# Two attention layers with gated heads on one core: where stores, inversions and output products stand

### What is the reference?

```python
def _L0_attn_ref(x, Wq, bq, Wk, bk, Wv, bv, Wo, bo):      # 16 heads of 8
    ...
    w = jnp.einsum('bshd,bzhd->bhsz', q, k)
    w = w / jnp.sqrt(jnp.float32(DV))
    w = jax.nn.softmax(w, axis=-1)
    vw = jnp.einsum('bhsz,bzhd->bshd', w, v)
    ...
    out = vw @ Wo.T + bo
    return out

def _L0_ffn_ref(x, Wq, ..., query_embedding):             # 16 heads of 8, 1 shared, top 3 of 15 routed
    ...
    q_norm = q / jnp.linalg.norm(q, axis=-1, keepdims=True)
    q_scaled = (q_norm + query_embedding[None]) * jax.nn.softplus(temperature)[None]
    attn = jnp.einsum('bhqd,bhkd->bhqk', q_scaled, k) / math.sqrt(hd)
    attn = jax.nn.softmax(attn, axis=-1)
    h = jnp.einsum('bhqk,bhkd->bhqd', attn, v)
    ...
    out = h * masked_gates.sum(axis=-1, keepdims=True)
    return out @ Wp.T + bp

x = L0_attn_x                                             # (2, 1024, 128), float32
x = x + _L0_attn_ref(_layernorm(x, axis=-1), ...)
x = x + _L0_ffn_ref(_layernorm(x, axis=-1), ...)
```

### What does the change do?

Of the six clock-holding matmuls ahead of the first pair, two stay. The load of a segment's denominators is issued ahead of the loads of its sums, and the inversion runs at step index 5 in place of 6. The extras of a boundary move by one step, the last (`r`, 1) by two. On GpSimd the K parts of a layer-2 segment are stored as soon as they are there; the q parts are stored after the load of the running segment's last pair has landed. In the first two pairs the turn stands after two of its step's score tiles instead of ahead of them.

```diff
-        for s, kind, n in ((2, "y", 0), (3, "y", 1), (8, "t", 0), (9, "t", 1), (10, "q", 0), (11, "q", 1),
-                           (13, "n", 0), (14, "k", 0), (16, "k", 1), (18, "v", 0), (19, "v", 1),
-                           (21, "r", 0), (24, "r", 1)):
+        for s, kind, n in ((3, "y", 0), (4, "y", 1), (9, "t", 0), (10, "t", 1), (11, "q", 0), (12, "q", 1),
+                           (14, "n", 0), (16, "k", 0), (17, "k", 1), (19, "v", 0), (20, "v", 1),
+                           (22, "r", 0), (26, "r", 1)):
...
-SUMS_STEP, SUMS_AT = 6, [PAIRS, 2 * PAIRS, 3 * PAIRS]
+SUMS_STEP, SUMS_AT = 5, [PAIRS, 2 * PAIRS, 3 * PAIRS]
...
+def turn_at(p, s, j):
+
+    return s == TURN_STEP and j == (2 if p in FIRST_STEPS else 0) and p + 1 < ALL_PAIRS
...
             for qt in range(FIRST_AHEAD):
                 for hh, kh in ((0, 0), (0, 1), (1, 0), (1, 1)):
                     maxima(1, qt, hh, kh)
-                keep_clock()
-            for _ in range(3):
-                keep_clock()
+                if qt + 1 < FIRST_AHEAD:
+                    keep_clock()
...
                 nc.gpsimd.tensor_tensor(KB[:, 0, :], KR[:, :], KB[:, 1, :], ALU.subtract).then_inc(k_third, 1)
+                pool.wait_ge(k_third, g + 1)
+                store(g, False)
                 dve_taken(pool, "r", g, 1)
...
                 pool.wait_ge(q_third, g + 1)
+                before = PAIRS * g - 1
+                pool.wait_ge(ld_st[before % BUFS], 64 * (before // BUFS + 1))
+                store(g, True)
...
                 wait(pool, on_ready, e)
+                heads = slice(H * e, H * (e + 1))
+                pool.dma_start(DC[:, :], os_[heads, :, DH, :].rearrange("h a (k n) -> (h a) k n", n=128))\
+                    .then_inc(dc_loaded, 16)
                 for qh in range(2):
...
             def divide(e):
 
                 heads = slice(H * e, H * (e + 1))
-                pool.dma_start(DC[:, :], os_[heads, :, DH, :].rearrange("h a (k n) -> (h a) k n", n=128))\
-                    .then_inc(dc_loaded, 16)
...
                 queries2(B + b)
-                store(B + b, True)
-                pool.wait_ge(k_third, B + b + 1)
-                store(B + b, False)
```

More of the change, by code:

```diff
@@ L147, in _number_banks @@
         for s in range(TILES):
-            if s == TURN_STEP and p + 1 < ALL_PAIRS:
-                ST_USE["turn", p + 1] = len(ST_USE)
             for ahead, qt in due(p, s):
@@ L153, in _number_banks @@
             for j in range(4):
+                if turn_at(p, s, j):
+                    ST_USE["turn", p + 1] = len(ST_USE)
                 ST_USE["score", p, s, j] = len(ST_USE)
@@ L557, in pair @@
                 for s in range(TILES):
-                    if s == TURN_STEP and p + 1 < ALL_PAIRS:
-                        turn_maxima(p + 1)
                     rows = [(p + ahead, qt) for ahead, qt in due(p, s) if p + ahead < ALL_PAIRS]
                     for j in range(4):
+                        if turn_at(p, s, j):
+                            turn_maxima(p + 1)
                         scores(p, s, j)
@@ L680, in pair @@
                     step = TILES * p + s
-                    if s == TURN_STEP and p + 1 < ALL_PAIRS:
-                        take_turn(p + 1)
                     for j in range(4):
+                        if turn_at(p, s, j):
+                            take_turn(p + 1)
                         use = ST_USE["score", p, s, j]
```

### What does the profiler show before the change?

The page is one execution under the profiler, slowest core; times in us unless marked ns, Lnnn a source line. Parts: engine busy times, 40 slices in busy tenths (PEclk is TensorE's granted clock), DMA queues, the critical chain, the costliest instruction groups (busy, mean ns, idle before and its releaser), DMA issues.

```text
span 719.9 us, 16046 instructions
## 1 busy us (share of the span) xinstructions
PE 663.7 (92%) x6500; PEld 191.3 (27%) x6500; DVE 648.3 (90%) x734; ACT 600.6 (83%) x1136; POOL 178.3 (25%) x192
## 2 busy tenths in 40 slices
PE   3589989999999899998999799999999999999993
PEld 1132222222222223322222223332222222222322
DVE  4888999999999887998999787899899999999477
ACT  3455989999999688797999577789899999999890
POOL 4456000000001157880001134894000110000000
PEclk9789999999999999999999899999999999999997
DMA  3515010000002010023102200015101310010021
GB/s 107 185 33 199 24 31 25 30 26 29 28 26 78 20 31 23 17 77 139 32 25 64 56 26 8 24 32 193 38 24 32 89 31 27 28 29 5 7 86 30
DMA packets 22061, 36.20 MB, mean 50 GB/s; under 512 B 5192, under 2 KB 9320, under 8 KB 21988
## 3 DMA queue, kind: packets, MB, share of 16 engines
q1 hardware_dynamic: 18068, 22.14, 10.2%
q0 software_dynamic: 3920, 13.04, 5.3%
HBM read 18.60 MB, written 16.11 MB: 48 GB/s over the span
## 4 chain that ended last, share of the span: by engine, by line
PE 67%; DVE 19%; issue 4%; ACT 4%; DMA 3%; POOL 2%; SPq 1%; DVEq 0%; POOLq 0%; ACTq 0%
PE PV L535 30%; PE ST L520 28%; DVE NM L813 14%; DMA STK<-k_parts 3%; ACT PT L688 3%; PE MX L476 2%; PE ST L591 1%; PE ST L585 1%; ACT E L702 1%; PE MX L591 1%; DVE stats L895 1%; PE ST L501 1%; PE MX L619 1%; PE MX L629 1%; POOL ONN L1178 1%
## 5 line engine op out<-in xcount | busy, mean ns | idle before, releaser
L813 DVE TENSOR_REDUCE NM<-MX 128x1 f32<-128x1024 f32 x512 | 585.5, 1214 | 28.1 <-PE MX L476 26.9
L688 ACT ACTIVATE PT<-ST 128x512 f32<-128x512 f32 x1024 | 555.2, 596 | 59.3 <-PE ST L520 44.1
L535 PE MATMUL PV<-PT,VA 128*32 128x256 f32 x4096 | 328.6, 393 | 5.0 <-ACT E L702 5.0
L476 PE MATMUL MX<-STK,STQ 62*128 62x512 bf16 x1024 | 311.5, 387 | 17.0 <-DVE NM L813 6.6
L520 PE MATMUL ST<-STQ,STK 64*128 64x512 bf16 x1024 | 313.0, 383 | 0.6 <-ACT PT L688 0.3
L535 PEld LDWEIGHTS PV<-PT,VA 128*32 128x32 f32 x4096 | 81.2, 108 | 216.1 <-issue 120.4
L520 PEld LDWEIGHTS ST<-STQ,STK 64*128 64x128 bf16 x1024 | 61.9, 94 | 205.6 <-ACT PT L688 179.7
L1061 POOL TENSOR_SCALAR NB<-TM 16x128 bf16<-16x128 f32 x31 | 8.9, 288 | 353.9 <-ACT TM L709 343.3
L476 PEld LDWEIGHTS MX<-STK,STQ 62*128 62x128 bf16 x1024 | 59.7, 94 | 33.5 <-DVE NM L813 21.5
L1123 POOL TENSOR_TENSOR RN<-N,half_neg 128x32 f32<-128x32 f32 x8 | 43.5, 5435 | 7.0 <-ACT N L725 6.8
L585 PE MATMUL ST<-W,XN 128*128 128x128 f32 x32 | 7.6, 366 | 11.9 <-ACT XN L760 11.0
(11 more groups left out here) (136 smaller groups left out, 285.6 us busy)
## 6 DMA issues: line engine op xcount, KB each, us to landing
STQ<-q_parts SPq DMA_DIRECT2D x62, 96.0 KB
STK<-k_parts SPq DMA_DIRECT2D x62, 96.0 KB
q_parts<-QB POOLq DMA_DIRECT2D x9, 256.0 KB, 2.7
q_parts<-QB POOLq DMA_DIRECT2D x3, 768.0 KB, 5.4
k_parts<-KB POOLq DMA_DIRECT2D x9, 256.0 KB, 5.2
k_parts<-KB POOLq DMA_DIRECT2D x3, 768.0 KB, 9.1
head_sums<-E SPq DMA_DIRECT2D x124, 18.0 KB
STQ<-NB SPq DMA_DIRECT2D x128, 2.0 KB
```

The costliest lines, as they stand in the source:

```text
L476: done = nc.tensor.matmul(MX[:, use % 2, here], STQ[rows, pm % BUFS, qt * 128:(qt + 1) * 128], STK[rows, pm % BUFS, here], start=True, sto ...
L535: last = nc.tensor.matmul(PV[32 * g:32 * g + 32, cols], VA[:, p // PAIRS % 2, v:v + 32], PT[:, s % 2, j, cols], start=(s == 0 and part == ...
L688: nc.scalar.activation(PT[:, s % 2, j, :], st_bank(use), ACT.Exp).then_inc(st_taken, 1)
L813: nc.vector.tensor_reduce(NM[:, pm % 2, c:c + 1], MX[:, use % 2, :], AX.X, ALU.max, negate=True)\
```

### What were the times without the change?

| what | value |
|---|---|
| median of 3 runs (lowest to highest) | 722.36 us (720.71 to 723.39) |
| profiled execution, its own time and its span | 721.66 us, 719.9 us |
| mean granted TensorE clock of the profiled execution | 0.978 |
| busy: PE, DVE, ACT, POOL | 663.7 (92%), 648.3 (90%), 600.6 (83%), 178.3 (25%) us |
| chain that ended last | PE 67%, DVE 19%, issue 4%, ACT 4%, DMA 3%, POOL 2% |

### What did the forecast say?

TensorE, VectorE and ScalarE were taken as nearly full away from the boundary ends, so only idle stretches count: 2 + 2.8 + 3.6 + 2 + 5 = 15.4 us, about 11 realised, giving 711.5 us, range 707 to 717.

### What happened to the run time?

Faster: a run takes 2.7% less time than it did.

The changed kernel takes 702.89 us (median, 702.5 to 706.09), beside 722.88 us for the kernel before on the same chip: a ratio of 0.9732, 95% interval 0.969 to 0.9775. That is 20 us less, and outside the range of the prediction on the fast side.

A forecast was written before the change was run, and what follows sets the result against it.

The forecast's parts named there:

- the discount: Whole kernel: of 15.4 us about 11 realised, as VectorE is full between boundaries and early K stores may delay a turn.
- the head: Before the first pair: removing four clock-holding matmuls is worth about 2 us, VectorE's idle time, not their 3.7.
- the waits: Segment boundaries: y products' waits for scaled sums, 2.8 and 3.6 us, should both vanish with 4.4 us of cover.
- the clock: Second boundary: granted clock dragged to 0.82 by the wait; keeping TensorE busy returns perhaps 2 us more.
- the stores: Load of each boundary's last pair: K stored early and q held removes DMA contention, about 2.5 us per boundary, twice.
- the products: Both boundaries: earlier inversion and later y, 2.2 us each, remove waits of 2.8 and 3.6 us; perhaps 2 us more from clock.
- The risk that was named: Head and boundaries: granted clock falls, delayed turn stalls next scores, gains eaten, about 723 us; within 0.5% given 0.11.

The follow-up runs named there:

- the products put back: The changed kernel with the step plan of the boundary extras, the inversion step and the order of the denominators' load as before: 713.89 us.

### Why was the prediction wrong in size and right in kind?

The kernel became faster, as forecast, and each of the idle stretches that were named went away; but it gained 20 us where 11 were forecast (702.89 us beside a range of 707 to 717). Between the two profiled executions, whose pairs of heads can be laid side by side, the gain is 19.2 us.

**The main cause.** At a segment boundary the head sums of the ended segment, scaled by their inverted denominators, feed the first output products (`y`), which run among the next segment's pairs. The largest part of the gain, 8.0 of the 19.2 us, lies in the pairs that hold this work: TensorE had waited 2.8 and 3.6 us for the scaled sums at the two boundaries, and the granted clock had fallen behind the second wait; the waits went because the denominators are inverted one step earlier. With the step plan of the extras, the inversion step and the order of the loads put back together, the kernel took 713.89 us, 11.0 more than the changed one; its profiled execution is 12.6 us longer, of which 9.9 lie in these pairs (5.2 and 4.6). With only the steps put back and the early inversion left it took 702.70 us, no longer than the changed kernel. With only the inversion and the order of loads put back, and the later steps left, it took 707.57 us, the waits stayed, 2.1 and 1.6 us, and these pairs were 3.4 us longer. So the early inversion is needed, and enough. The later products are neither: without the early inversion they would have saved two thirds of the loss (3.4 in place of 9.9 us), and beside it they cost 1.3 us. The earlier load of the denominators was put back only together with the inversion; by the trace of the kernel before it was not needed, for that load was issued at 220.0 us, such loads landed 3.2 to 4.4 us after their issue, and an inversion one step earlier would have begun at about 225.5 us (an estimate: 15.2 us into pair 8, as in the changed kernel).

**The step that failed first: the discount.** The terms (2 us for the head, 2.8 + 3.6 for the waits, 2 for the clock, 5 for the stores) added up to 15.4 us, and the prediction then counted 11 as realised, because VectorE is full between the boundaries and because the K stores, issued ahead of a row-maxima turn, might delay it. Neither happened. The pairs that hold no extras and no inversion take 18.05 and 18.44 us before and after, so nothing is given back there. The split of the turn's maxima in pair 12 starts 14.2 us into the pair both with the K stores early and with the stores put back, so the turn is not delayed. VectorE and ScalarE stood still behind the waits for the sums as well (2.9 and 4.0 us at the first boundary of the kernel before), and these waits were won whole. The gap between the 11 us and the 19.2 of the profiles is thus 8.2 us: the discount 4.4, the turns of the head 2.1, the stores 1.0 and the start of pair 0 1.1, less 0.4 for the products.

**The term that was left out: the turns of the head.** Removing the four clock-holding matmuls was put at 2 us, and it is that: with them back the kernel took 704.99 us, 2.1 more, and VectorE's idle time of 1.98 us was back to the digit. The prediction was right that their own 3.70 us do not count. But it gave no term to the turn of the first two pairs (the transpose of the row maxima), which now stands behind two score tiles. With the turns put back, pairs 0 and 1 are 1.06 and 1.01 us longer. The list of waits of the kernel before had shown this as a wait of TensorE for VectorE, 2.2 us in two pieces, between 62 and 110 us:

```profile
PE ST L501 <- DVE NM L813: 2.2, 2, 1.1
```

The head is thus worth 4.1 us. Another 1.1 us in the profiled executions lies ahead of pair 0, whose start varies by 1.3 us from kernel to kernel whichever part is undone.

**The term that was right by its sum and wrong in its reason: the products.** 2.8 + 3.6 + 2 = 8.4 us stood for them, and in the profiles pairs 8 to 12 and 16 to 20 lost 2.1 + 5.9 = 8.0 us. The reason was that one step of earlier inversion brings 2.2 us, and one step of later products another 2.2. In fact the sums alone came 4.4 us earlier against the start of pair 9 (6.2 in place of 10.6 us into it): 2.3 us of it is the step of the inversion, 0.6 is pair 8, which now holds the inversion and is that much longer, and 1.5 is the transfer of the reciprocals, which now goes out ahead of the pair's load and not behind it, so that GpSimd waits 3.75 in place of 5.22 us for it. That the load is what made the difference of 1.5 us is a reading of the order of issue; it was not tried apart.

**The clock's share.** The two waits were not far apart, 2.8 and 3.6 us, but their costs were. In the kernel before, pair 9, which held the first, took 24.89 us in place of 21.61, 3.3 more; pair 17, which held the second, took 28.29 in place of 21.60, 6.7 more. (The four pairs around each are 1.2 and 0.8 us longer in the changed kernel, which leaves 2.1 and 5.9.) Most of the difference is the clock: behind the second wait the eight products took 2.05 us, where at the full level of 2.4 GHz they took 1.13 to 1.16.

```profile
239.51 1.13 PE L619 MATMUL MX<-W,ONN 128*128 128x128 f32 x8 [2.80 <-POOL ONN L1178]
```

```profile
409.53 2.05 PE L619 MATMUL MX<-W,ONN 128*128 128x128 f32 x8 [3.58 <-POOL ONN L1178]
```

The windows of that kernel behind the two waits (column before the last two: granted clock):

```profile
238.00:246.00 8.00, 6.49 (x64) 3.02 (x64) 4.97 (x9) 3.85 (x8) 1.36 (x1) 1.00 0.00 0
```

```profile
407.00:416.00 9.00, 6.47 (x37) 3.03 (x38) 3.14 (x3) 2.17 (x4) 2.34 (x1) 0.62 0.00 0
```

In the Trainium skill, the page "TensorE: Matmul & The Clock Gate", section "HAM oscillation — how this bites in real kernels", describes a wait for data after which the next tile starts at the low clock; the second boundary agrees with it, and behind the first one's shorter wait, 2.80 us, the clock stayed. The second wait was 0.8 us longer than the first, which leaves of the difference of 3.4 us about 2.6 for the clock (an estimate from these rows): the 2 us that the prediction set down for it were of the right order for the execution that it read. With the products put back the clock fell at both boundaries.

**The stores: near in the sum, and not a part by themselves.** The parts of the new segment are stored by GpSimd while the load of the running segment's last pair is due. The prediction said 2.5 us per boundary; pairs 13 and 21, in which TensorE waits for that load, lost 3.8 and 2.1 us, 6.0 in all. But with only the stores put back the kernel took 705.26 us, and those pairs grew by 0.9 and 1.0 us: in the company of the new products and the early inversion TensorE's product waits 0.6 us for the load in pair 13, not 2.1 (its weight load waits 0.9 and 1.0 us in the two pairs, where it waited 2.4 and 2.1), and the clock stays at 1.00, where in pair 13 of the kernel before it was 0.86. The stores are issued 1.4 us ahead of that load before the change and 1.0 us ahead of it with the stores put back, and the load's fourth issue took 1.50 us in the one and 0.69 in the other. Whether this explains the rest of the difference is open. That stores issued by GpSimd and a load issued by SyncE slow each other is what the traces show: in the kernel before the DMA share is 0.89 from 320.9 to 331 us, with the wait for the load at its end; in the changed kernel, with the stores moved, it is 0.35 from 313 to 324 us, and no wait for the load is left. The Trainium skill, on its page "DMA: Bandwidth & Descriptors", section "Issuing engines are not separate DMA queues", says that transfers run on the same 16 DMA engines and interleave, whichever engine issued them; the traces agree with that.

**The risk that was named.** Without the clock-holding matmuls the granted clock was to fall at the head and eat the gains. It fell in two of the six profiled executions of kernels without them (with the products back, and with the inversion back): the clock was 0.69 to 0.88 between 54 and 70 us, and pair 0 took 23.5 to 23.7 us in place of 21.28. So the risk is real, but it costs 2.2 to 2.4 us when it strikes, about what the matmuls cost always. It did not strike in the profile of the changed kernel. The times say that it may be common: with the matmuls put back the four executions lie within 0.8 us, at mean granted clocks of 0.983 and 0.984; the changed kernel took 702.5 to 703.01 us three times, at 0.985, and 706.09 us once, at 0.979. Where the clock was lower in that one was not recorded. By these few times, removing the matmuls is worth 2 us only in the executions in which the clock holds.

### What carries over to other kernels?

When the rows name a wait during which every full engine stands still, count it whole, or write beside the discount which row shows the engine that takes it back; the discount here had none, and took 4.4 us off. Also look through the list of waits for pieces that a small part of the diff removes (here 2.2 us at two turns that got no term). A chain of small transfers that is moved ahead of a fixed point of the schedule (here a pair's load) may gain more than the step by which it is moved (here 1.5 us more, as far as the order of issue tells): compare its distance to the point, not to the old time. Where two parts of a change relieve the same stretch, undo each alone: in pairs 13 and 21 the stores were worth 6 us beside the old products and 2 beside the new, and of two ways to cover one wait (invert earlier, multiply later) the first made the second a small loss.

### What did the runs show of the hardware?

The granted clock fell at the head with no long wait of TensorE near it. In the kernel with the products back TensorE was busy 6.12 of the 7.40 us from 54.6 to 62 us, its waits for VectorE were at most 0.5 us each, and the matmuls around 59 us went from 0.38 to 0.60 us each and stayed there to about 65 us:

```profile
58.73 0.39 PE L525 MATMUL ST<-STQ,STK 64*128 64x512 bf16 x1
...
59.30 0.63 PE L525 MATMUL ST<-STQ,STK 64*128 64x512 bf16 x1
...
60.40 0.61 PE L525 MATMUL ST<-STQ,STK 64*128 64x512 bf16 x1
```

The same program stretch ran at a clock of 1.00 in the profile of the changed kernel. At the boundaries the clock stayed at 1.00 behind waits for the sums of 2.80, 2.1 and 1.6 us, and fell behind waits of 3.58, 3.3 and 3.8 us. But in the kernel before it also fell behind a 2.1 us wait for a load, to 0.86 in the window 331 to 342.8 us, and behind the like wait of 1.8 us in pair 21 it stayed at 1.00, so the length of the wait alone does not settle it (2.80 us passed, 2.1 did not):

```profile
331.00:342.80 11.80, 10.11 (x92) 2.32 (x96) 8.29 (x8) 7.84 (x16) 0.71 (x2) 0.86 0.04 16
```

```profile
504.00:513.70 9.70, 8.63 (x92) 2.28 (x96) 7.87 (x7) 7.49 (x15) 0.71 (x2) 1.00 0.03 12
```
